# A four-layer graph network on one core: the first routing goes into the expert stage, normalisations go into the gathers

**Profiler page.** How to read it: one execution, slowest core, us unless ns; L and a number is a source line. 1 busy time by engine, 2 the same in 40 slices (tenths; PEclk the granted TensorE clock), 3 DMA queues, 4 the chain that set the end, 5 groups by cost and what they waited for, 6 DMA issues and landing times. The chain is left out here.

```text
span 2626.9 us, 39157 instructions
## 1 busy us (share of the span) xinstructions
PE 1981.1 (75%) x12688; PEld 1587.2 (60%) x12689; DVE 1519.6 (58%) x2752; ACT 1120.7 (43%) x2100; POOL 392.4 (15%) x339
## 2 busy tenths in 40 slices
PE   4888879747929538837796489745999995699997
PEld 2455545436905327733395489725888884488887
DVE  7987761344360356652245555367999995355554
ACT  0468860015330127721153367423443331377674
POOL 1000000012010016730000377422000000011010
PEclk9999989958959868978898599866999996699999
DMA  1235463000023025644200445321233220000001
GB/s 49 101 154 207 200 227 126 17 17 17 1 86 121 4 95 150 181 134 161 73 1 7 137 158 171 104 83 48 89 97 97 70 68 13 14 13 24 24 13 40
DMA packets 133360, 222.59 MB, mean 85 GB/s; under 512 B 17565, under 2 KB 98973, under 8 KB 133075
## 3 DMA queue, kind: packets, MB, share of 16 engines
q1 hardware_dynamic: 122119, 190.51, 21.3%
q0 software_dynamic: 11088, 30.03, 3.8%
HBM read 146.27 MB, written 74.24 MB: 84 GB/s over the span
## 5 line engine op out<-in xcount | busy, mean ns | idle before, releaser
L837 PE MATMUL g_ps<-g_at,g_y 128*128 128x512 f16 x1170 | 261.9, 386 | 123.9 <-DMA g_at<-counts_t_high 118.3
L1957 DVE TENSOR_TENSOR e_h_low<-x_feat,e_h_high 128x512 fp32r<-128x512 f32 (+1 forms) x240 | 169.6, 709 | 245.1 <-ACT e_h_high L1882 245.1
L2243 DVE SCALAR_TENSOR_TENSOR att_masked<-dinv_row,att_thr,x_feat 128x512 fp32r<-128x512 f32 x400 | 277.2, 747 | 31.8 <-PE att_ps L2354 23.6
L837 PEld LDWEIGHTS g_ps<-g_at,g_y 128*128 128x128 f16 x1170 | 115.7, 99 | 267.9 <-DMA g_at<-counts_t_high 119.6
L1881 ACT ACTIVATE x_feat<-e_hps,e_b 128x512 f32<-128x512 f32 (+1 forms) x240 | 177.9, 741 | 202.2 <-issue 99.7
L2354 PE MATMUL att_ps<-att_xl_parts,att_masked 128*128 128x260 f32 x1600 | 230.0, 294 | 25.7 <-DVE att_masked L2243 23.1
L2354 PEld LDWEIGHTS att_ps<-att_xl_parts,att_masked 128*128 128x128 f32 x1600 | 203.4, 189 | 51.3 <-DVE att_masked L2243 40.4
L478 DVE TENSOR_TENSOR hot_key<-o_tok,dinv_row x240 | 195.4, 814 | 0.0
L526 PE MATMUL count_ps<-hot_key,hot_lo 128*128 x960 | 177.1, 309 | 18.5 <-DVE hot_key L478 13.6
L1824 PE MATMUL e_yps<-e_w_high,e_h_high 128*128 128x256 f32 (+1 forms) x640 | 182.9, 286 | 2.2 <-DVE e_h_low L1957 2.2
L1824 PE MATMUL e_yps<-e_w_high,e_h_low 128*128 128x256 f32 (+1 forms) x640 | 181.6, 284 | 0.0
(11 more groups left out here) (472 smaller groups left out, 4698.7 us busy)
## 6 DMA issues: line engine op xcount, KB each, us to landing
g_at<-counts_t_high SPq DMA_DIRECT2D x12, 2560.0 KB
x_feat<-counts_high SPq DMA_DIRECT2D x40, 640.0 KB, 4.1
e_w_in<-in_L_ffn_W SPq DMA_DIRECT2D x35, 512.0 KB, 4.0
e_w_in<-in_L_ffn_expert_w SPq DMA_DIRECT2D x56, 256.0 KB, 3.5
counts_t_high<-turn_high SPq DMA_DIRECT2D x20, 640.0 KB, 4.6
counts_t_low<-turn_low SPq DMA_DIRECT2D x20, 640.0 KB, 5.9
counts_high<-count_row SPq DMA_DIRECT2D x20, 640.0 KB, 2.9
counts_low<-count_row SPq DMA_DIRECT2D x20, 640.0 KB, 4.1
```

Of the source, the lines that this page charges most:

```text
L837: pe.matmul(ps[:, k, :], y2[:, part, s, k * P:(k + 1) * P], at[:, b % 2, :, s, :], start=(s == 0 and part == 0), stop=False, skip_group_ch ...
L1957: dve.tensor_tensor(h_parts[i][1][:, v % 2, f, 0:w], h_sb[i][:, f, 0:w], h_parts[i][0][:, v % 2, f, 0:w].bitcast(F32), ALU.subtract).then_ ...
L2243: dve.scalar_tensor_tensor(S[:, n % RING, :], EL[:, it % 2, u - 1, :], thr[:, t, h:h + 1], A[:, t, :], ALU.is_gt, ALU.mult).then_inc(maske ...
```

**Timings so far.**

- median of three runs: 2622.64 us
- the profiled execution: 2628.58 us, its span 2626.9 us
- busy TensorE, VectorE, ScalarE, GpSimd: 75%, 58%, 43%, 15% of the span
- granted TensorE clock, mean: 0.876 of full speed
- from the last linear part of g0 to the first expert matmul of e0: 509.29 to 607.97 us
- from the last linear part of g1 to the first instruction of e1: 892.75 to 945.42 us

**Reference program.**

```python
x = x + sage(layernorm(x))        # mean over the edges @ W_l.T + own @ W_r.T + b_r
x = x + moe0(layernorm(x))        # one routing for all nodes, see below
x = x + relu(layernorm(gcn(layernorm(x))) * gamma + beta)   # the second gather
x = x + moe1(layernorm(x))        # routing per node

# moe0: logits = mean(x, over nodes) @ Wr + br; softmax; capacity scaling; softmax again
# the two best of 8 experts, weights by a softmax over the two;
# out = sum of w_e * (gelu(x @ W1[e] + b1[e]) @ W2[e] + b2[e]); out = layernorm(out + x) * gamma + beta
```

**Modification.** Three things move.

1. The gathers g0 and g1 take over the normalisations behind them (n1; n4 and n5). As soon as a block's linear part is added up, VectorE makes its four statistics, the chain, the scalings (in g1 twice, with gamma, beta, clamp and add between); TensorE turns the block inside the next block's matmuls, before their fifteenth group of four (`TURN_AT`), and ScalarE evicts it. In g1 SyncE stores the rows two blocks later. The third gather (kind "keep") is left as it is.
2. The routing r0 moves into the stage e0. Half of the feature sum comes out of ScalarE's splitting of x. The mixed bias is multiplied out once, for one row, and added to five blocks at once.
3. The weights are loaded by SyncE, from two expert numbers in `picks`, where GpSimd gathered them by row numbers. In GpSimd's stream only the rest parts stay.

```diff
@@ phase_gather: TensorE
+            def turn(b):
+                pe.wait_ge(ready, (b + 1) * TB)
+                pe.wait_ge(turned_out, b * DK)
+                for k in range(DK):
+                    for q in range(TB):
+                        mm = pe.transpose(nps[:, k, q * P:(q + 1) * P], x_out[:, b * TB + q, k * P:(k + 1) * P], m.ident[:, :])
+                    mm.then_inc(turned, 1)
...
                 for s in range(NT):
+                    if normed and b and s == TURN_AT:
+                        turn(b - 1)
@@ phase_gather: ScalarE, behind the wait for lin_mm and before that for agg_mm
+                if b:
+                    norm_part(b - 1)
@@ phase_gather: VectorE
+            def add_to_x(b):
+                v, xv = part(m.o, b), part(m.x, b)
+                mean, tmp = stats(b, 0, m.o)
+                dve.scalar_tensor_tensor(off[:, b * TB:(b + 1) * TB], mean, -1.0, tmp, ALU.mult, ALU.mult).then_inc(off_made, 1)
+                dve.wait_ge(affine_in, 32)
+                dve.wait_ge(scaled, (b + 1) * TB)
...
+                own.join(dve.tensor_tensor(v, v, ga, ALU.mult))
+                own.join(dve.tensor_tensor(v, v, be, ALU.add))
+                own.join(dve.scalar_tensor_tensor(xv, v, 0.0, xv, ALU.max, ALU.add))
...
                 ins.then_inc(lin_out, 1)
+                dve.wait_ge(lin_out, b + 1)
+                if kind == "loop":
+                    add_to_x(b)
+                stats(b, ROOTS - 1, m.x)
+                scale_x(b, ROOTS - 1)
@@ phase_experts: loading, SyncE and GpSimd
-                    for k in range(DK):
-                        eng.indirect_dma_start(w_sb[0][:, u, k, :], None, mats[0], bass.IndirectOffsetOnAxis(
-                            ap=m.w1_rows[:, u, k:k + 1], axis=0)).then_inc(w_in[u], 16)
...
+                    e = eng.value_load(m.picks[0:1, u:u + 1], min_val=0, max_val=RX - 1)
...
+                sp.wait_ge(picks_made, 1)
...
-            if picked:
-                load_pair(pool, 0)
@@ phase_experts: ScalarE
+            if picked:
+                act.activation(x_parts[0][:, 1, 0:N], m.xT[:, 1, 0:N], ACT.Copy, accum_out=mean[:, 1:2]).then_inc(x_high, 1)
+                act.activation(x_parts[0][:, 0, 0:N], m.xT[:, 0, 0:N], ACT.Copy).then_inc(x_high, 1)
+                for i, ap in enumerate((lg[:, :, :], lg[:, :, :], r.d)):
+                    act.wait_ge(want_exp, i + 1)
+                    act.activation(ap, ap, ACT.Exp).then_inc(exped, 1)
```

More of the change, by code:

```diff
@@ L767, in _, with phase_gather @@
                         mm.then_inc(turned, 1)
-def phase_gather(nc, m, name, y, kind, w=None, w_self=None, bias=None):
+def phase_gather(nc, m, name, y, kind, w=None, w_self=None, bias=None, gamma=None, beta=None, kept=None):
     sem = nc.alloc_semaphore
@@ L794, in phase_gather, with part @@
         nc.psum_tensor(f"{name}_lin2", [P, TB, D], F32) as lin2,
+        nc.psum_tensor(f"{name}_nps", [P, DK, BLK], F32) as nps,
         nc.Block() as block,
     ):
+        normed = kind != "keep"
+        ROOTS = 2 if kind == "loop" else 1
+        TURN_AT = 14
+        want_root, root, off_made, scaled, ready, turned, turned_out, affine_in, stored = (
+            sem(f"{name}_{n}") for n in ("want_root", "root", "off_made", "scaled", "ready", "turned", "turned_out",
+                                         "affine_in", "stored"))
+        x_out = m.xn if kind == "loop" else m.o
+        def part(a, b):
+            return a[:, b * TB:(b + 1) * TB, :]
         @block.sync
@@ L807, in _, with keep_rows @@
                 sp.dma_start(bias_sb[:, :], bias.partition_broadcast(P)).then_inc(bias_in, 16)
+            if gamma is not None:
+                sp.dma_start(gb[:, 1, :], beta.partition_broadcast(P)).then_inc(affine_in, 16)
+                sp.dma_start(gb[:, 0, :], gamma.partition_broadcast(P)).then_inc(affine_in, 16)
+            def keep_rows(b):
+                sp.wait_ge(ready, (b + 1) * TB)
+                sp.dma_start(kept[b * BLK:(b + 1) * BLK, :].rearrange("(t p) d -> p t d", p=P),
+                             part(x_out, b)).then_inc(stored, 16)
             for c in range(NB):
@@ L821, in _ @@
                 load_low(b)
+                if kept is not None and b >= 2:
+                    keep_rows(b - 2)
+            if kept is not None:
+                keep_rows(NB - 2)
+                keep_rows(NB - 1)
+                sp.wait_ge(stored, 16 * NB)
         @block.tensor
         def _(pe):
+            def turn(b):
[5 more added lines that the diff above has]
+                    mm.then_inc(turned, 1)
             for b in range(NB):
@@ L872, in _, with take_root, norm_part @@
                 mm.then_inc(lin_mm, 1)
+            if normed:
+                turn(NB - 1)
         @block.scalar
         def _(act):
+            def take_root(b, i):
+                act.wait_ge(want_root, b * ROOTS + i + 1)
+                var = stat[:, i, 1, b * TB:(b + 1) * TB]
+                act.activation(var, var, ACT.Sqrt).then_inc(root, 1)
+            def norm_part(b):
+                take_root(b, 0)
+                if kind == "loop":
+                    act.wait_ge(off_made, b + 1)
+                    for t in range(b * TB, (b + 1) * TB):
+                        act.activation(m.o[:, t, :], m.o[:, t, :], ACT.Identity, bias=off[:, t:t + 1],
+                                       scale=stat[:, 0, 2, t:t + 1]).then_inc(scaled, 1)
+                    take_root(b, 1)
+                for k in range(DK):
+                    act.wait_ge(turned, b * DK + k + 1)
+                    act.activation(m.xT[:, k, b * BLK:(b + 1) * BLK], nps[:, k, :], ACT.Copy).then_inc(turned_out, 1)
             for c in range(NB):
@@ L1033, in _ @@
             pe.wait_ge(loaded, 16 * nload)
-            if kind == "mean":
-                pe.wait_ge(w_ready, 1)
-                for k in range(DK):
-                    mm = pe.matmul(psl[:, 0, :], mean_w[:, k, :], wr_sb[:, k, :], start=(k == 0), stop=(k == DK - 1))
-                mm.then_inc(pe_own, 1)
-            elif kind == "mlp":
+            if kind == "mlp":
                 for b in range(NB):
@@ L1126, in _ @@
                 top2_steps(own, dve, exp, L, s, no, wd, T, EX)
[L1127 to L1140, removed]
             dve.sem_inc(w_ready, 1)
@@ L1845, in _ @@
                 pe.wait_ge(bn_dve, 1)
+            if picked:
+                logits, mix = y_ps[:, 0, D:D + RX], y_ps[:, 2, D:2 * D]
+                pe.wait_ge(r_loaded, 48)
+                pe.wait_ge(mean_in, 1)
+                for k in range(DK):
+                    mm = pe.matmul(logits, mean_w[:, k, :], wr_sb[:, k, :], start=(k == 0), stop=(k == DK - 1))
+                mm.then_inc(r_pe, 1)
+                pe.wait_ge(w_ready, 1)
+                pe.transpose(y_ps[0:RX, 1, D:D + P], wd[:, 0, :], m.ident[:, :]).then_inc(r_pe, 1)
+                pe.wait_ge(w_turned, 1)
+                pe.matmul(mix, w_row[0:RX, :], bo_sb[0:RX, :], start=True, stop=True).then_inc(mixed, 1)
             pe.sem_inc(y_mm, YC)
@@ L1920, in _ @@
         def _(dve):
-            dve.sem_inc(y_add, TB)
+            if not picked:
+                dve.sem_inc(y_add, TB)
             for i in range(NH):
@@ L1945, in _ @@
             for b in range(NB):
-                cut = slice(b * BLK, (b + 1) * BLK)
-                dve.wait_ge(x_high, b + 1)
+                cut = slice(b * BLK, b * BLK + (width(b) if picked else BLK))
+                if not picked:
+                    dve.wait_ge(x_high, b + 1)
                 dve.tensor_tensor(x_parts[1][:, :, cut], m.xT[:, :, cut], x_parts[0][:, :, cut].bitcast(F32),
                                   ALU.subtract).then_inc(x_low, 1)
+            if picked:
+                low_weights(dve, 0, 0, 0, first_low)
+                dve.wait_ge(mixed, 1)
+                for b in range(NB):
+                    v = dest[:, b * TB:(b + 1) * TB, :]
+                    dve.tensor_tensor(v, v, y_ps[:, 2, D:2 * D].unsqueeze(1).to_broadcast([P, TB, D]), ALU.add)
+                dve.sem_inc(y_add, TB)
```

126 lines of the change are left out of this document (87 added, 39 removed).

**Effect.** New time over old: 0.973, so faster.

The changed kernel took 2552.10 us (median of 4 runs, 2550.19 to 2555.15) against 2623.14 us beside it: ratio 0.973, 95% interval 0.9713 to 0.9746. The saving is 71.0 us, 65.0 were forecast, and the time lies within the range. The profiled executions differ by more, 2628.58 - 2550.19 = 78.4 us.

What follows compares the result with a forecast made beforehand. Time lay open around the two gathers: whole-array normalisations, a routing chain of short VectorE steps, GpSimd's row-by-row weight load. Savings of 7.2 + 50.3 + 7.5 = 65.0 us from 2622.64 gave 2557 us, range 2545 to 2574.

Steps and rivals of the forecast that it cites:

- First gather: First gather with its normalisation done per block: no wait at the transposes, next stage at 526.9 not 534.14, 7.2 us saved.
- Routing and experts: Merged routing and first expert stage: first expert matmul 23.5 us after the start instead of 73.83, 50.3 us saved.
- The bound of 15.2 us for the load: Rival for the expert weights: cast 15.2 us after the first issue, as with GpSimd's gathers; 2566 us, chance 0.08.
- Second gather: Second gather with two normalisations per block: 24.8 us added in the blocks, 20.3 us at the end, 7.5 us saved.
- clock charges: Second gather: 1.6 us lost to the 1.2 GHz clock after each of four TensorE waits, range 0 to 3.2.
- The block of 17.00 us: Second gather's block of 78 matmuls, called its first, used to place the transposes 12.2 us into a block.
- The rival that it stays up: Rival: TensorE keeps 2.4 GHz through the second gather's 3.6 us waits; saving 71.4 us, time 2551 us, chance 0.15.
- the sum in which it falls four times: Main forecast: the clock falls behind all four second-gather waits, 1.6 us each; 65.0 us saved, 2557 us, chance 0.67.

Runs made afterwards that it cites:

- The load alone: Kernel before, with SyncE loading the two experts by picked numbers instead of GpSimd's twenty row gathers, stages still apart: 2608.23 us, ratio 0.9943.

**Why the prediction was right, and where it was off.**

- **First gather.** No wait at the transposes. The blocks cost 3.6 us for 4.0, the last block's chain 9.6 (512.11 to 521.70) for 9.9, the tail 3.48 for 3.67: 8.2 us saved for 7.2. Its first matmul also came 0.8 us earlier than before, which the 8.2 don't hold.
- **Routing and experts.** 23.2 us to the first matmul for 23.5, each step within 0.6: exponential 6.0 (6.4), first transfer 12.3 (12.8), cast 6.34 later (6.12), GpSimd's end 4.52 later (4.55). The bound of 15.2 us for the load was right to leave at a small chance. The load alone, 15.5 us by the times and 17.8 by its profile, is about a third of the term; what the row numbers, the bias spread over twenty tiles, the stage boundary and the copies beside the routing each brought of the rest was not taken apart.
- **Second gather.** The term that was mis-sized: 14.3 us saved where 7.5 were forecast. Up to the last block's chain it cost 18.7 us (853.53 - 716.44 less 892.75 - 774.36), not 24.8. The chain is 15.0 us (741.88 to 756.85) for 15.5, so the waits are 3.0 and not 3.6, 2.4 us in four blocks; and two clock charges of 1.7 and 1.5 us came in place of four of 1.6, another 3.2. The end is 18.6 us, not 20.3: the chain is 0.6 shorter, the tail 3.7 us for 4.82. Against it stands 1.0 us that the sum left out: gamma and beta now stand ahead of SyncE's tile loads (708.88 to 716.44 from the stage's start to the first matmul, against 767.83 to 774.36). The block of 17.00 us that the prediction calls the first is the second; the sum needs just that one.
- **The clock.** The rival that it stays up, and the sum in which it falls four times, were both half right. The measured time lies nearer to that rival's 2551 us than to the forecast's 2557, but not by its mechanism: two falls came, and the shorter waits and end made up for them. The Trainium skill ("TensorE: Matmul & The Clock Gate", section "HAM oscillation — how this bites in real kernels") tells of a kernel whose bursts of matmuls stand behind DMA waits of about 3 to 5 us and begin cold each time. The measurement here differs: stops of 2.96 to 3.06 us did that in two of four cases, of 1.23 to 1.33 us in none, of 6.41 to 6.50 us in all four, so neither a charge for each wait nor none was right.

By stage the sum was 73.1 - 65.0 = 8.1 us too small: 1.0 in the first gather, 0.3 in the merge, 6.8 in the second gather. The medians give 6.0, which their spread allows.

**What to carry to other kernels.**

A normalisation folded into a matmul stream costs what its chain is late at the place where its result is consumed: compare the chain's length with that place, and move the place (14 to 18 of 20 sources made the stage 15.8 us shorter, of 163.3). Sum a stage from rows of the same form and shape elsewhere in the kernel; that held to 0.6 us a step in the merged stage; where the clock can fall, a row of one stop is no price for all of them. Count the queue of every engine that the change adds to, the small loads in front of the first tile too.

**What was not expected of the hardware.**

- Stops of one length (about 3 us) are followed by 1.2 GHz or not. In the second gather the outcome repeated in four profiles in which nothing ahead in the stage had moved; in the counting stage, the same in every kernel, the second stop had a fall in seven of twelve profiles.
- Loads of one row to all partitions ahead of five tile loads lengthen those tiles' issue on SyncE: from 2.76 to 5.01 us with one row in the first gather, from 2.94 to 5.61 with three in the second. By which mechanism, no run here shows.
- An unchanged part of 1676 us varied by 10 us between profiles.
